# Keys' weights of seven head pairs folded elementwise on VectorE in an attention and expert kernel

## Chip, cores and metric

One Trainium2 chip, 8 cores. Each core works on one element of the batch of 8 with its own copy of the weights; the cores don't exchange anything. The metric is the device time in microseconds of the slowest core, from one launch. A profile shows each engine of one core: PE is TensorE, PEld its weight loads, DVE VectorE, ACT ScalarE, POOL GpSimd, SP SyncE.

## The reference

```python
def layer_norm(x, w, b):                       # over the last axis, 128 wide
    return (x - mean) * rsqrt(var + 1e-5) * w + b

def xcond(x, latents, shift, scale, ...):      # x: context 1601 x 128, latents: 256 x 128
    x = layer_norm(x, ln1_w, ln1_b)
    lat = layer_norm(latents, ln2_w, ln2_b) * (1 + scale) + shift
    q = lat @ Wq.T                             # 16 heads of 64
    k, v = split(concat(x, lat) @ Wkv.T)       # 1601 context rows and 256 latent rows
    out = softmax(q @ k.T / 8) @ v             # per head
    return out @ Wo.T

x = x + xcond(ctx, layernorm(x), cond, cond, ...)
x = x + experts(layernorm(x))                  # router with top 2 of 16, plus shared units
```

The affine map of a norm can be moved into the weights. A context row is rows_in (normalised) times ln1_w plus ln1_b, a latent row is the normalised row times (1 + cond) * ln2_w plus (1 + cond) * ln2_b + cond. The kernel never applies the maps to rows; it multiplies the keys' and values' weights by them instead. It also puts a constant 1 in place of feature 0 of each normalised row (the other 127 determine it, as they sum to zero), so each folded weight has the weight of feature 0 subtracted from the others and the bias term in place of feature 0.

## The kernel before

The attention runs in 8 passes p, one for a pair of heads. A pass has KT = 15 steps k, one for each tile of 128 rows of the 1857 (1601 context, 256 latents). In one step TensorE does the scores of the tile n + LEAD (LEAD is 3) and then the values of tile n. Each is a split product: three fp32r products of 512 columns (L1028, L1029, L1030) from a high and a low part of the operands. Between the two stand the uses of the step, which slot_uses(p) writes out by hand (L104): products whose results go to one of three misc banks of PSUM (MB = 3). The banks are taken strictly in turn, in the order of the list TURNS.

Around TensorE, each step has: ScalarE's exps (L567, L568: the exponential twice, into p32 and rounded into p_hi), GpSimd's p_lo = p32 - p_hi (L496, both operands in SBUF), and on VectorE what empties the misc banks. In pass 0 GpSimd also has rows_low (L479), the low part of the rows in four groups, of which group 1 comes right behind p_lo of tile 2. exps(n) waits for p_lo(n - 3), values(n) for p_lo(n).

VectorE's work for the pass p + 1, spread over pass p:
- queries_out (L778 to L781): q of the pass from a bank to SBUF; in pass 0 at step 0 for pair 1, otherwise at step 9 for pair p + 2.
- weighed_low (L783): behind TensorE's weigh (L1081, which multiplies the keys' weights wk by q) and ScalarE's g_hi, it writes g_lo = misc - g_hi (L775) and frees the two banks. At step 3 in pass 0, at step 13 later.
- maximum (L794): 16 reductions of a bank each, for the shift of the softmax; in pass 0 from step 4 on, later from step 0 of the next pass on.
- shift and latent_shift (L805 to L814): five operations on one row, at step 11 of pass 0 and step 10 of the others. latent_shift(0) comes just ahead of pass 0.

late_low (L889) does p_lo for four late tiles on VectorE. L915 writes a small pattern from two slices of ident near the end.

The keys' weights are folded by TensorE: keys(s, c) (L1057) multiplies the transposed weights of the pairs in KEY_PAIRS[c] by the matrix t1 (context, s = 0) or t2k (latents, s = 1), a 128-column fp32 product for each pair (L1064), into a misc bank, and ScalarE's keys_out (L549) copies the bank to context_keys or over wk_t. Pair 0 is done ahead of all passes, pairs 1 to 3 in pass 0 at steps 1 and 2, pairs 4 to 7 in pass 2 at steps 3 and 4. wk_t has the transposed layout: features on partitions.

Of the kernel before, what the change touches and what calls it, by code (L numbers as in the profile page):

```python
# [79 lines left out]
KEY_PAIRS = [(0, 1), (1, 4), (4, PAIRS)]  # L80
# [23 lines left out]
def slot_uses(p):  # L104

    at = {k: [] for k in range(KT + 1)}
    if p == 0:
        at[0].append(("q", 1))
        at[1].append(("wk", 0, 1))
        at[2].append(("wk", 1, 1))  # L110
        at[3] += [("g", 1, 0), ("g", 1, 1)]
        for j in range(4):
            at[(6, 8, 10, 12)[j]].append(("m2", j))
    else:
        for i in range(2):
            at[3 + i].append(("final", p - 1, i))
    if p == 2:
        at[3].append(("wk", 0, 2))
        at[4].append(("wk", 1, 2))
    if p + 1 < PAIRS:  # L120
        for j in range(16):
            k = 4 + 6 * j // 16 if p == 0 else [0, 0, 1, 1, 2, 2, 3, 4, 5, 5, 6, 6, 7, 7, 8, 8][j]
            at[k].append(("max", p + 1, j))
        at[11 if p == 0 else 10].append(("shift", p + 1))
    if p + 2 < PAIRS:
        at[9].append(("q", p + 2))
        at[13] += [("g", p + 2, 0), ("g", p + 2, 1)]
    if p == PAIRS - 1:
        at[KT] += [("final", p, 0), ("final", p, 1)]
    return at  # L130


FIRST = [("wk", 0, 0), ("lat",), ("q", 0), ("wk", 1, 0), ("g", 0, 0), ("g", 0, 1)]
# [25 lines left out]
def build(nc, a, out):  # L159
    ctx = ExitStack()  # L160
    with ctx:  # L161
# [3 lines left out]
        def sb(name, shape, dt=F32):  # L165
            return ctx.enter_context(nc.sbuf_tensor(name, shape, dt))
# [43 lines left out]
        less_bias = sb("less_bias", [P, 1])  # L210
        m_all = sb("m_all", [P, H, D])
# [68 lines left out]
        wk_in = sem("wk_in")  # L280
        wq_in = sem("wq_in")
# [99 lines left out]
        def _(sp):  # L381
# [10 lines left out]
            sp.dma_start(wk_t[:, P:], a["wk_t"][:, P:]).then_inc(wk_in, 16)  # L392
# [19 lines left out]
        def _(pool):  # L412
# [8 lines left out]
            nc.gpsimd.memset(wk[0][:, :, 0:1], 0.0).then_inc(consts_done, 1)  # L421
# [103 lines left out]
        def _(act):  # L525
# [23 lines left out]
            def keys_out(s, c):  # L549
                lo, hi = KEY_PAIRS[c]  # L550
                first = 1 - s
                take(("wk", s, c), lambda m: [(wk[s][:, lo:hi, first:D], m[:, 0:(hi - lo) * D].rearrange("p (t d) -> p t d", d=D)[:, :, first:D])])
# [30 lines left out]
            def beside(u):  # L583
                if u[0] == "wk":
                    keys_out(u[1], u[2])
                elif u[0] == "m2":
# [43 lines left out]
            keys_out(0, 0)  # L630
# [5 lines left out]
            keys_out(1, 0)  # L636
# [101 lines left out]
        def _(dve):  # L738
# [43 lines left out]

            def weighed_low(p):  # L783
                for h in range(2):
                    c = slice(SX * h, SX * h + SX)
                    low(("g", p, h), g_hi_done, 2 * p + h + 1,
                        lambda m: [(g_lo[p % 2][:, :, c], m.rearrange("p (s n) -> p s n", s=2), g_hi[p % 2][:, :, c])])
# [218 lines left out]
        def _(pe):  # L1006
# [50 lines left out]
            def keys(s, c):  # L1057

                lo, hi = KEY_PAIRS[c]

                def emit(m):
                    for pair in range(lo, hi):
                        weights = wk_t[:, pair * P:pair * P + P] if pair else first_wk
                        ins = mm(m[:, (pair - lo) * P:(pair - lo + 1) * P], weights, (t1, t2k)[s][:], start=True, stop=True)  # L1064
                    return ins
                use(("wk", s, c), emit)
# [14 lines left out]
            def weigh(p):  # L1081
# [113 lines left out]
            def beside(u):  # L1195
                j = u[-1]
                if u[0] == "wk":
                    keys(u[1], j)
                elif u[0] == "m2":
# [25 lines left out]
            keys(0, 0)  # L1225
# [7 lines left out]
            keys(1, 0)  # L1233
# [33 lines left out]
            pe.wait_ge(wk_in, 16)  # L1267
# [106 lines left out]
def laid_out(x, ctx_1024, cond_1024, L0_xcond_ln1_w, L0_xcond_ln1_b, L0_xcond_ln2_w, L0_xcond_ln2_b, L0_xcond_Wq, L0_xcond_Wkv,  # L1374
# [11 lines left out]
        "wk_t": c(L0_xcond_Wkv[:inner].T),  # L1386
# [8 lines left out]
             **repeated} for b in range(CORES)]  # L1395
# [13 lines left out]
```

## Time and profile before

| | us |
|---|---|
| median of 3 runs (lowest to highest) | 291.64 (290.78 to 292.28) |
| the profiled execution | 290.5 |
| its span, slowest core | 288.7 |
| spans of the eight cores | 288.0 to 288.7 |
| busy: TensorE, VectorE, ScalarE, GpSimd | 279.2, 166.2, 188.7, 205.5 |

The table is read so: the span lies 1.8 us under the time of its execution, and that execution 1.1 us under the median. All cores do the same work and agree within 0.3%, so one core can be read for all. TensorE is busy nearly all the time, but that is an average: the first 30 us (norms, transposes, the first maxima) and the last 30 (experts) have other limits than the passes between them. In a timeline row the columns are the start, the busy time, the engine, the line, the operation with output and inputs, and the count of merged operations; what stands in brackets is the idle time ahead and what ended it.

### The profile page before, as it was taken

How to read it: one execution, taken by the hardware profiler on the slowest of the kernel's cores; microseconds unless marked ns; L12 is line 12 of the kernel's file. 1: busy time of each engine (PE TensorE's matmuls, PEld its weight loads, DVE VectorE, ACT ScalarE, POOL GpSimd, SP SyncE). 2: the span in 40 equal slices, each digit the busy share in tenths (PEclk: the TensorE clock that was granted, in tenths of full speed). 3: DMA queues.
4: the chain of work that ended last, by engine and by line, in shares of the span. 5: the costliest groups of instructions: out<-in, count | busy, mean ns of one | idle time of the engine just before them, and what ended most of it. 6: DMA issues, size and time to landing. Idle time of an engine off the chain costs nothing. (4 is left out here: it accounts for less than half of the span.)

```text
span 288.7 us, 4380 instructions; the slowest of 8 cores (288.0 to 288.7 us)
## 1 busy us (share of the span) xinstructions
PE 279.2 (97%) x1463; PEld 226.9 (79%) x1463; DVE 166.2 (58%) x365; ACT 188.7 (65%) x378; POOL 205.5 (71%) x217
## 2 busy tenths in 40 slices
PE   6898999999999999999999999999999999999996
PEld 5576777678877887788778877887888888678995
DVE  4788166556664556466645664665566417347664
ACT  0786975586668566866686568556957797634552
POOL 5965986567877649777777777767698879813563
PEclk9999999999999999999999999999999999999999
DMA  7800002100000000300000000004100000000000
GB/s 159 264 6 0 1 0 74 65 0 2 0 0 2 1 0 13 126 0 1 1 2 0 0 3 0 0 2 165 53 2 0 0 1 3 1 0 0 2 0 20
DMA packets 2404, 7.01 MB, mean 24 GB/s; under 512 B 397, under 2 KB 974, under 8 KB 2254
## 3 DMA queue, kind: packets, MB, share of 16 engines
q1 hardware_dynamic: 2094, 6.53, 7.2%
q8 instruction: 12, 0.20, 0.3%
q10 hardware_dynamic: 288, 0.20, 0.2%
q14 instruction: 10, 0.08, 0.1%
HBM read 6.60 MB, written 0.13 MB: 23 GB/s over the span
## 5 line engine op out<-in xcount | busy, mean ns | idle before, releaser
L496 POOL TENSOR_TENSOR p_lo<-p,p_hi 128x512 fp32r<-128x512 f32 (+1 forms) x116 | 150.6, 1301 | 54.3 <-ACT p_hi L568 44.2
L567 ACT ACTIVATE p<-score 128x512 f32<-128x512 f32 (+1 forms) x120 | 72.0, 600 | 68.6 <-PE score L1030 68.0
L794 DVE TENSOR_REDUCE part_max<-misc 128x1 f32<-128x418 f32 (+1 forms) x128 | 76.8, 638 | 32.5 <-PE misc L1110 21.6
L568 ACT ACTIVATE p_hi<-score 128x512 fp32r<-128x512 f32 (+1 forms) x120 | 71.5, 595 | 0.0
L1028 PE MATMUL o_ps<-p_hi,keys_split 128*128 128x512 f32 (+1 forms) x120 | 51.1, 426 | 0.4 <-POOL p_lo L496 0.3
L1028 PE MATMUL score<-g_hi,keys_split 128*128 128x512 f32 (+1 forms) x120 | 47.8, 399 | 0.6 <-DVE g_hi L805 0.5
L1030 PE MATMUL o_ps<-p_lo,keys_split 128*128 128x512 f32 (+1 forms) x120 | 47.4, 395 | 0.0
L1030 PE MATMUL score<-g_lo,keys_split 128*128 128x512 f32 (+1 forms) x120 | 47.3, 394 | 0.0
L1029 PE MATMUL o_ps<-p_hi,keys_split 128*128 128x512 f32 (+1 forms) x120 | 47.3, 394 | 0.0
L1029 PE MATMUL score<-g_hi,keys_split 128*128 128x512 f32 (+1 forms) x120 | 47.2, 393 | 0.0
L1110 PE MATMUL misc<-keys_split,g_hi 128*128 128x418 f32 (+1 forms) x96 | 32.4, 402 | 0.1
L1028 PEld LDWEIGHTS o_ps<-p_hi,keys_split 128*128 128x128 f32 (+1 forms) x120 | 22.6, 188 | 6.4 <-POOL p_lo L496 2.3
L1028 PEld LDWEIGHTS score<-g_hi,keys_split 128*128 128x128 f32 (+1 forms) x120 | 22.1, 184 | 7.0 <-issue 1.8
L1030 PEld LDWEIGHTS score<-g_lo,keys_split 128*128 128x128 f32 (+1 forms) x120 | 22.1, 184 | 6.1
L1030 PEld LDWEIGHTS o_ps<-p_lo,keys_split 128*128 128x128 f32 (+1 forms) x120 | 22.5, 188 | 5.3
L1029 PEld LDWEIGHTS score<-g_hi,keys_split 128*128 128x128 f32 (+1 forms) x120 | 22.1, 184 | 5.7
L1029 PEld LDWEIGHTS o_ps<-p_hi,keys_split 128*128 128x128 f32 (+1 forms) x120 | 22.7, 189 | 3.1 <-issue 0.5
L775 DVE TENSOR_TENSOR g_lo<-misc,g_hi 128x512 fp32r<-128x512 f32 x16 | 10.3, 686 | 25.3 <-ACT g_hi L536 25.3
L1110 PEld LDWEIGHTS misc<-keys_split,g_hi 128*128 128x128 f32 x96 | 18.0, 189 | 4.6 <-issue 1.0
L521 POOL TENSOR_TENSOR p_lo<-p,p_hi 128x256 fp32r<-128x256 f32 x17 | 12.4, 739 | 8.0 <-ACT p_hi L713 6.3
L821 DVE RECIPROCAL rden<-misc 128x2 f32<-128x2 f32 x14 | 2.4, 171 | 19.1 <-PE misc L1171 19.1
L1217 PE MATMUL o_ps<-filler 128*128 128x512 f32 x38 | 11.8, 453 | 1.4 <-DVE filler L852 1.4
(228 smaller groups left out, 432.8 us busy)
## 6 DMA issues: line engine op xcount, KB each, us to landing
early<-in_units SPq DMA_DIRECT2D x2, 960.0 KB, 5.7
early<-in_units SPq DMA_DIRECT2D x1, 1536.0 KB, 7.4
early<-in_ctx SPq DMA_DIRECT2D x2, 384.0 KB, 5.4
early<-in_wv SPq DMA_DIRECT2D x2, 256.0 KB, 6.8
early<-in_wo_t SPq DMA_DIRECT2D x2, 256.0 KB, 8.9
early<-in_wk_t SPq DMA_DIRECT2D x1, 448.0 KB, 9.4
early<-in_wq_t SPq DMA_DIRECT2D x1, 448.0 KB, 9.9
head<-in_head ACTq DMA_DIRECT2D x1, 130.5 KB, 3.3
```

The source lines that it names most:

```text
L496: nc.gpsimd.tensor_tensor(p_lo[0:k, n % RP, :], p32[0:k, n % R32, :], p_hi[0:k, n % RP, :].bitcast(F32), ALU.subtract).then_inc(lows_done, 1)
L521: nc.gpsimd.tensor_tensor(hidden_lo[:, u % RH, :], hidden[:, u % RH, :], hidden_hi[:, u % RH, :].bitcast(F32), ALU.subtract).then_inc(low_ ...
L567: nc.scalar.activation(p32[0:k, n % R32, :], score[0:k, n % SBANKS, :], ACT.Exp)
L568: nc.scalar.activation(p_hi[0:k, n % RP, :], score[0:k, n % SBANKS, :], ACT.Exp).then_inc(exps_done, 1)
L775: ins = nc.vector.tensor_tensor(dst, src, hi.bitcast(F32), ALU.subtract)
L794: nc.vector.tensor_reduce(part_max[:, part, c:c + 1], misc[:, i, 0:width], AX.X, ALU.max).then_inc(emptied[i], 1)
L821: chain(nc.vector.reciprocal(rden[:], view[:, :, D]))
L1028: mm(dst, lo, x_hi, start=start, stop=False)
L1029: mm(dst, hi, x_hi, start=False, stop=False)
L1030: return mm(dst, hi, x_lo, start=False, stop=stop)
L1110: return mm(m[:, 0:hi - lo], lhs(0), cols_hi[:, lo:hi], start=True, stop=True)
L1217: mm(o_ps[:, bank, :], filler[:, 0:P], filler[:], start=True, stop=True)
```

## The change

The keys' weights of pairs 1 to 7 come in their natural layout (key features on partitions, input features along the row), and the affine map is applied along the row on VectorE. For that the five vectors (cond, ln1_w, ln1_b, ln2_w, ln2_b) are loaded once more, repeated on all 128 partitions (vec_rows, 320 KB). row_vectors makes the latents' factor and the difference of the biases from them; fold_keys does the pairs of one FOLDED group in eight operations. FOLD_AT says when: pairs 1, and 2 and 3, at steps 0 and 1 of pass 0, pairs 4 to 7 at step 11 of pass 1, each ahead of the step's other work on VectorE. TensorE's keys() of those pairs and ScalarE's copies go, and with them four turns of the misc banks. Pair 0 stays as it was. The arithmetic is the same up to rounding.

```diff
-KEY_PAIRS = [(0, 1), (1, 4), (4, PAIRS)]
+FOLDED = [(1, 2), (2, 4), (4, PAIRS)]
+FOLD_AT = [(0, 0), (0, 1), (1, 11)]
...
     if p == 0:
         at[0].append(("q", 1))
-        at[1].append(("wk", 0, 1))
-        at[2].append(("wk", 1, 1))
...
-    if p == 2:
-        at[3].append(("wk", 0, 2))
-        at[4].append(("wk", 1, 2))
...
-FIRST = [("wk", 0, 0), ("lat",), ("q", 0), ("wk", 1, 0), ("g", 0, 0), ("g", 0, 1)]
+FIRST = [("wk", 0), ("lat",), ("q", 0), ("wk", 1), ("g", 0, 0), ("g", 0, 1)]
...
-            sp.dma_start(wk_t[:, P:], a["wk_t"][:, P:]).then_inc(wk_in, 16)
+            sp.dma_start(vec_rows[:, :, :], a["vec_rows"]).then_inc(vec_rows_in, 16)
+            sp.dma_start(wk[1][:, 1:, :], a["wk"][:, 1:, :]).then_inc(wk_in, 16)
...
+            def row_vectors():
+
+                cond, bias1, w2, b2 = (vec_rows[:, i, :] for i in (0, 2, 3, 4))
+                chain(nc.vector.tensor_tensor(bias1, cond, bias1, ALU.subtract))
+                chain(nc.vector.tensor_scalar(cond, cond, 1.0, None, ALU.add))
+                nc.vector.tensor_tensor(w2, cond, w2, ALU.mult)
+                chain(nc.vector.tensor_tensor(b2, cond, b2, ALU.mult))
+                chain(nc.vector.tensor_tensor(b2, b2, bias1, ALU.add))
+
+            def fold_keys(lo, hi):
+
+                n = hi - lo
+                context, latent = (wk[t][:, lo:hi, :] for t in range(2))
+                w1, lat_row, less_row = (vec_rows[:, i:i + 1, :].to_broadcast([P, n, D]) for i in (1, 3, 4))
+                chain(nc.vector.tensor_tensor(context, latent, less_row, ALU.mult))
+                chain(nc.vector.tensor_reduce(first_feature[:, lo:hi], context, AX.X, ALU.add))
+                chain(nc.vector.tensor_tensor(context, latent, w1, ALU.mult))
+                chain(nc.vector.tensor_tensor(latent, latent, lat_row, ALU.mult))
+                for keys in (context, latent):
+                    ins = nc.vector.tensor_tensor(keys[:, :, 1:D], keys[:, :, 1:D], keys[:, :, 0:1].to_broadcast([P, n, D - 1]), ALU.subtract)
+                chain(ins)
+                nc.vector.memset(context[:, :, 0:1], 0.0)
+                nc.vector.tensor_copy(latent[:, :, 0], first_feature[:, lo:hi]).then_inc(keys_folded, 1)
...
             for p in range(PAIRS):
                 at = slot_uses(p)
                 for k in range(KT + 1):
+                    if (p, k) == (0, 0):
+                        dve.wait_ge(vec_rows_in, 16)
+                        row_vectors()
+                        dve.wait_ge(wk_in, 16)
+                    if (p, k) in FOLD_AT:
+                        fold_keys(*FOLDED[FOLD_AT.index((p, k))])
                     for u in at[k]:
...
                 for i, n in banks:
                     pe.wait_ge(emptied[i], n)
+                for c, (first, _) in enumerate(FOLDED):
+                    if p == first:
+                        pe.wait_ge(keys_folded, c + 1)
                 for s in range(2):
-                    for c, (first, _) in enumerate(KEY_PAIRS):
-                        if p == first:
-                            written(("wk", s, c))
+                    if p == 0:
+                        written(("wk", s))
...
-            pe.wait_ge(wk_in, 16)
             pe.wait_ge(wq_in, 16)
```

`chain` adds a wait for the operation itself before VectorE goes on to the next.

## Rows read from the trace of the kernel before

**Rows 1.** The page, busy time of each engine, its share, instructions.
```profile
PE 279.2 (97%) x1463; PEld 226.9 (79%) x1463; DVE 166.2 (58%) x365; ACT 188.7 (65%) x378; POOL 205.5 (71%) x217
```

**Rows 2.** Windows view: stretch, its length, busy time by engine, granted clock, DMA.
```profile
30.00:60.00 30.00, 29.88 (x140) 22.28 (x140) 14.99 (x27) 20.31 (x42) 22.83 (x20) 1.00 0.10 34
```

**Rows 3.** Timeline of TensorE, pass 0, around the first group of keys' products.
```profile
31.80 0.40 PE L1030 MATMUL score<-g_lo,keys_split 128*128 128x512 f32 x1
32.04 0.83 PE L1064 MATMUL misc<-t,early 128*128 128x128 f32 x6
...
32.94 0.39 PE L1029 MATMUL o_ps<-p_hi,keys_split 128*128 128x512 f32 x1
```

**Rows 4.** Timeline of TensorE, pass 2, step 3.
```profile
98.18 1.06 PE L1064 MATMUL misc<-t,early 128*128 128x128 f32 x8
98.99 0.48 PE L1110 MATMUL misc<-keys_split,g_hi 128*128 128x512 f32 x1
```

**Rows 5.** The page, DMA issues: KB each, us to landing.
```profile
early<-in_wk_t SPq DMA_DIRECT2D x1, 448.0 KB, 9.4
```

**Rows 6.** Timeline of VectorE, pass 0, from latent_shift(0) to g_lo.
```profile
28.87 0.68 DVE L814 TENSOR_TENSOR g_lo<-misc,g_hi 1x512 fp32r<-1x512 f32 x1
...
38.07 1.29 DVE L775 TENSOR_TENSOR g_lo<-misc,g_hi 128x512 fp32r<-128x512 f32 x2 [6.87 <-ACT g_hi L536]
```

**Rows 7.** Timeline of VectorE, operations of known sizes.
```profile
30.77 0.42 DVE L781 COPY q<-misc 128x256 f32<-128x256 f32 x1 [1.22 <-PE misc L1079]
...
251.44 0.69 DVE L889 TENSOR_TENSOR p_lo<-p,p_hi 128x512 fp32r<-128x512 f32 x1 [2.35 <-ACT p_hi L568]
...
259.55 0.29 DVE L927 TENSOR_TENSOR y_lo<-misc,y_hi 128x128 fp32r<-128x128 f32 x1 [0.55 <-ACT y_hi L697]
```

**Rows 8.** Timeline of TensorE, pass 0: weigh(1), first and third maximum of pair 1.
```profile
36.27 0.70 PE L1092 MATMUL misc<-q,context_keys 64*128 64x256 f32 x4
...
38.83 0.28 PE L1108 MATMUL misc<-keys_split,g_hi 128*128 128x256 f32 x1
...
39.41 0.39 PE L1108 MATMUL misc<-keys_split,g_hi 128*128 128x256 f32 x1
```

**Rows 9.** Timeline of GpSimd, pass 0.
```profile
29.18 3.77 POOL L496 TENSOR_TENSOR p_lo<-p,p_hi 128x512 fp32r<-128x512 f32 x3 [3.80 <-ACT p_hi L568]
32.91 1.56 POOL L479 TENSOR_TENSOR keys_split<-early,keys_split 128x640 fp32r<-128x640 f32 x1
34.42 5.02 POOL L496 TENSOR_TENSOR p_lo<-p,p_hi 128x512 fp32r<-128x512 f32 x4
```

**Rows 10.** Timeline of GpSimd and of VectorE, 240 to 243 us.
```profile
240.19 1.29 POOL L496 TENSOR_TENSOR p_lo<-p,p_hi 128x512 fp32r<-128x512 f32 x1 [0.54 <-ACT p_hi L568]
241.43 1.47 POOL L505 TENSOR_TENSOR projections<-early,projections 128x384 fp32r<-128x384 f32 x1
...
240.96 1.07 DVE L889 TENSOR_TENSOR p_lo<-p,p_hi 128x512 fp32r<-128x512 f32 x1
241.95 0.98 DVE L915 TENSOR_TENSOR pattern<-ident 128x16 f32<-128x16 f32 x1
```

**Rows 11.** Timeline of GpSimd and of VectorE, 58 to 61 us.
```profile
58.65 1.81 POOL L496 TENSOR_TENSOR p_lo<-p,p_hi 128x512 fp32r<-128x512 f32 x1 [0.76 <-ACT p_hi L568]
...
59.05 0.27 DVE L912 COPY acc<-x_in 128x256 f32<-128x256 f32 x1
```

**Rows 12.** Windows view, the last stretch.
```profile
286.00:288.70 2.70, 0.34 (x3) 0.19 (x2) 0.57 (x2) 0.00 (x0) 0.00 (x0) 0.81 0.17 49
```

**Rows 13.** Timeline of VectorE, GpSimd and TensorE, end of pass 1, start of pass 2.
```profile
86.36 0.68 DVE L814 TENSOR_TENSOR g_lo<-misc,g_hi 1x512 fp32r<-1x512 f32 x1
...
86.22 4.08 POOL L496 TENSOR_TENSOR p_lo<-p,p_hi 128x512 fp32r<-128x512 f32 x3 [0.39 <-ACT p_hi L568]
91.67 2.69 POOL L496 TENSOR_TENSOR p_lo<-p,p_hi 128x512 fp32r<-128x512 f32 x2 [1.37 <-ACT p_hi L568]
...
91.93 0.28 PE L1108 MATMUL misc<-keys_split,g_hi 128*128 128x256 f32 x1
```

More of the change, by code:

```diff
@@ L210, in build @@
         less_bias = sb("less_bias", [P, 1])
+        vec_rows = sb("vec_rows", [P, 5, D])
+        first_feature = sb("first_feature", [P, PAIRS])
         m_all = sb("m_all", [P, H, D])
@@ L280, in build @@
         wk_in = sem("wk_in")
+        vec_rows_in = sem("vec_rows_in")
+        keys_folded = sem("keys_folded")
         wq_in = sem("wq_in")
@@ L420, in _ @@
                                     pattern=[[-1, P]], channel_multiplier=1)
-            nc.gpsimd.memset(wk[0][:, :, 0:1], 0.0).then_inc(consts_done, 1)
+            nc.gpsimd.memset(wk[0][:, 0, 0:1], 0.0).then_inc(consts_done, 1)
             for e in range(E):
@@ L547, in value_weights_out, with keys_out @@
                 nc.scalar.activation(dst, value_bank(j).rearrange("p (t d) -> p t d", d=D), ACT.Copy).then_inc(value_copied, 1)
-            def keys_out(s, c):
-                lo, hi = KEY_PAIRS[c]
+            def keys_out(s):
                 first = 1 - s
-                take(("wk", s, c), lambda m: [(wk[s][:, lo:hi, first:D], m[:, 0:(hi - lo) * D].rearrange("p (t d) -> p t d", d=D)[:, :, first:D])])
+                take(("wk", s), lambda m: [(wk[s][:, 0, first:D], m[:, first:D])])
             def weighed_high(p):
@@ L583, in beside @@
             def beside(u):
-                if u[0] == "wk":
-                    keys_out(u[1], u[2])
-                elif u[0] == "m2":
+                if u[0] == "m2":
                     value_weights_out(2 * VALUE_PARTS + u[1])
@@ L629, in _ @@
             act.wait_ge(consts_done, 1)
-            keys_out(0, 0)
+            keys_out(0)
             i, n = TURNS.turn(("lat",))
@@ L635, in _ @@
             take(("q", 0), lambda m: [(q[:], m[:, 0:SX])])
-            keys_out(1, 0)
+            keys_out(1)
             act.wait_ge(rstd_done, 2)
@@ L1055, in value_weights, with keys @@
                     ins.then_inc(value_multiplied, 1)
[L1057 to L1066, printed above, removed]
+            def keys(s):
+                use(("wk", s), lambda m: mm(m[:, 0:P], first_wk, (t1, t2k)[s][:], start=True, stop=True))
             def turn_rows(j):
@@ L1196, in beside @@
                 j = u[-1]
-                if u[0] == "wk":
-                    keys(u[1], j)
-                elif u[0] == "m2":
+                if u[0] == "m2":
                     pe.wait_ge(t2_done, 1)
@@ L1224, in _ @@
             pe.wait_ge(t1_done, 1)
-            keys(0, 0)
+            keys(0)
             keep_busy(BUSY[1])
@@ L1232, in _ @@
             pe.wait_ge(t2k_done, 1)
-            keys(1, 0)
+            keys(1)
             weigh(0)
@@ L1385, in laid_out @@
         "wq_t": c(L0_xcond_Wq.T),
-        "wk_t": c(L0_xcond_Wkv[:inner].T),
+        "wk": c(np.transpose(L0_xcond_Wkv[:inner].reshape(PAIRS, P, D), (1, 0, 2))),
         "wv": c(np.transpose(L0_xcond_Wkv[inner:].reshape(PAIRS, P, D), (1, 0, 2))),
@@ L1394, in laid_out @@
     return [{"x": c(x[b]), "ctx": c(ctx_1024[b]), "head": c(np.concatenate(head + [np.stack([cond_1024[b]] + norms, axis=1)], axis=1)),
-             **repeated} for b in range(CORES)]
+             "vec_rows": c(np.broadcast_to(np.stack([cond_1024[b]] + norms), (P, 5, D))), **repeated} for b in range(CORES)]
 def kernel(**inputs):
```

## The prediction

> **What bounds the kernel now.** I read the page's busy line first [rows 1]: TensorE is busy 97% of the span. The windows view shows the same inside the eight attention passes: 29.88 of 30 us in the stretch from 30 to 60 us, at the full granted clock [rows 2]. So a product that is taken out there is worth its own time, and anything that makes TensorE wait there is paid in full. The question is therefore which engine becomes late when the work moves. The two places where it lands are pass 0, steps 0 and 1 (about 30 us), and pass 1, step 11 (about 87 us); I read the timeline of each engine there.
>
> **What is removed.** In pass 0, steps 1 and 2, two groups of six 128-column products. The last score product before the first group starts at 31.80, the group at 32.04, the second value product behind it at 32.94 [rows 3]. Products of 512 columns follow one another at 0.235, so without the group the 1.14 from the first to the last of these shrink to 0.47: 0.67 us each, 1.35 us for both (the second group, at 34.11, repeats the pattern). In pass 2, steps 3 and 4, two groups of eight: 98.18 to 98.99, 0.81 us each [rows 4], 1.62 for both. Upper bound of the gain: 2.97 us. The four ScalarE copies of the results go too; ScalarE isn't late there, so they count nothing. The misc banks are taken in turn, and four turns fewer only shift which bank a user gets: each still follows the third user before it, and none of the new neighbours is later than the old. Zero.
>
> **DMA.** One more transfer, vec_rows, 128 x 5 x 128 x 4 = 320 KB, ahead of the keys' and queries' weights. Transfers of this queue land in the order of issue; wk_t lands 9.4 us after its issue [rows 5], at about 14 us, and 320 KB is less than its 448 KB. Nobody needs either before 30 us. Zero, with up to 0.5 us against it if it slows the value weights' transfers that TensorE waits for at 11.7 us.
>
> **What is added in pass 0.** VectorE ends latent_shift(0) at 28.87 + 0.68 = 29.55 and was then almost free until its g_lo at 38.07 [rows 6]. Now it gets row_vectors (five operations of 128 x 128) and fold_keys(1, 2) (five products or subtractions of 128 x 128, one reduction, two tiny ones) before queries_out(1), and fold_keys(2, 4) behind it. By duration alone that looks hidden. A tensor_tensor of 128 x 128 takes 0.29 us, one of 128 x 512 0.69 [rows 7], so 256 wide about 0.42 (an estimate between them); chained, each costs 0.03 more. Row_vectors 1.6, the first fold 2.1, queries_out 0.42 [rows 7]: done at 33.7. TensorE asks for q at weigh(1), 36.27 before [rows 8], 34.92 with the 1.35 saved. Not late.
>
> But all ten of those operations read two operands from SBUF (one, the addition of 1, is a copy-like operation from SBUF to SBUF), which VectorE hardly ever does in this kernel, and GpSimd works without a break from 29.18 to 39.44: seven p_lo products and one rows_low [rows 9]. The only places where the trace shows this pair is late_low (L889) and the spreader's pattern (L915). Alone, L889 takes 0.69 us [rows 7]; beside GpSimd 1.07 [rows 10]. Two readings are possible. A rate: everything costs 1.56 times as much. Or an exclusive turn: GpSimd's p_lo that started at 240.19 ends at 241.48; L889 ends 0.55 later at 242.03; GpSimd's next, started at 241.43, ends at 242.90 (1.47 instead of 0.99); L915, started at 241.95, ends at 242.93, 0.98 us for only 16 columns [rows 10]. A rate can't turn sixteen columns into 0.98 us. Each waits for the other's end, and a waiting one goes next. So I take the turn: per VectorE operation one whole GpSimd operation passes.
>
> The Trainium skill (page "SBUF — State Buffer", sections "SBUF: two separate sides" and "Who interferes with whom") says that a VectorE instruction with two SBUF inputs and a GpSimd instruction that reads SBUF exclude each other for the whole instruction, the second one blocking fully. The trace agrees with it at L915, and by it the result is the slow one below; with a proportional slowdown it would be the 1.56 rival.
>
> The working by turns. After its release a GpSimd p_lo needs 1.14 us: one started at 58.65, took 1.81 and so ended at 60.46, while VectorE's copy ended at 59.32 [rows 11]. After GpSimd's end a VectorE operation needs 0.55 for 512 columns and 0.03 for 16 [rows 10], so about 0.15 for 128. One turn is 1.29 us. Operation 1 (the subtraction) waits for the p_lo that ends at 29.18 + 1.29 = 30.47 and ends at 30.62. Seven more follow, behind p_lo 1 and 2, rows_low (0.3 longer: 1.56 against 1.26 [rows 9]) and p_lo 3 to 6: 30.62 + 7 x 1.29 + 0.3 = 39.95. GpSimd has these seven p_lo at hand, as TensorE gets through its scores 3 to 6 before it blocks. The reduction lies inside a turn. The last two run alone, 0.32 each, then 0.15 of small ones: 40.7; queries_out: 41.1. TensorE reaches weigh(1) at 34.92 and stands for 6.2 us. That swallows the 1.35 saved here.
>
> Next late: fold_keys(2, 4) sits in VectorE's queue ahead of weighed_low(1). GpSimd has run dry by then, as its next input comes from score 7 behind the blocked weigh, so it costs its plain time: six at 0.45 plus 0.2, until 44.0. Then g_lo, two at 0.69 less overlap, 1.29 [rows 6], until 45.3, and TensorE's third maximum product, which stood at 39.41 right behind g_lo [rows 6, 8], stands at 45.35. **+5.9 us.** The nearest bounds: if the two unchained pairs and the addition of 1 don't give way, two or three turns less, +2.5; if GpSimd passes more than one operation per turn, +8.
>
> **The clock.** The trace shows the granted clock at full level, 2.4 GHz, except at the very end: the window from 286 us to the end, in which TensorE works 0.34 of 2.7 us and then has nothing left, shows 0.81 of it [rows 12]. Between two levels that is 1.0 us at 1.2 GHz, behind the last products. A wait of 6.2 us will do this too. How long it stays low no row shows. From weigh(1) to the third maximum is 3.14 us, of which 2.56 to the first maximum are work [rows 8]; at half clock that is 41.15 + 2 x 2.56 = 46.3, and the third maximum 0.5 later at 46.8 instead of 45.35: **+1.4**, between 0 and another 1.4 if a further step runs at half.
>
> **What is added in pass 1.** fold_keys(4, 8), 128 x 512, at step 11. VectorE ends latent_shift(2) at 86.36 + 0.68 = 87.04, and GpSimd has three p_lo in a row from 86.22 [rows 13]. Multiplication 1 waits for the end of the first, 87.51, and ends at 88.06; reduction inside the turn; multiplication 2 behind the second p_lo, 89.2 + 0.55 = 89.75; multiplication 3 behind the third, 90.9 + 0.55 = 91.45; subtraction 1, 92.15; subtraction 2 behind the next p_lo, whose input came at 91.67 before [rows 13], 93.3 + 0.55 = 93.85; small ones 94.05. Only then comes weighed_low(3); its first half is ready at 94.7. TensorE's second maximum product of pass 2 needs that bank and stood at 91.93 [rows 13]: **+2.8 us**, with +1.8 if the two subtractions stay together, +0.3 if nothing gives way (six at 0.72 plus 0.2: 91.55, first half 92.2). GpSimd is held up by some 0.5 us per turn, 2 us in all; its products are used about 3 us after they are made, so TensorE doesn't see it. This idle time may lower the clock as well; I take 0, at most +1.4.
>
> **The sum.** 5.9 + 1.4 + 2.8 - 1.6 = +8.5 us. The profiled execution took 290.5 us around a span of 288.7; it would be 299.0 around 297.2. The median of the runs is 291.64, so I forecast 300.1 us, 2.9% more.
>
> **The rivals.**
> (A) A rate instead of turns, 1.56 times. Row_vectors 2.4 and the first fold 2.8 bring queries_out to 35.2 against the asked 34.92; fold_keys(2, 4) then takes 4.1 until 39.3, the third maximum is at 40.65 instead of 39.41: +1.2. In pass 1 five at 1.1 plus 0.9 give 93.5, first half 94.2: +2.3. Less 1.6: +1.9, 293.5 us. L889's 1.07 alone is for it, L915 against. Chance 0.06.
> (B) The other side: VectorE goes first each time and isn't slowed, GpSimd is. One row is for it: VectorE's copy at 59.05 took an undisturbed 0.27 while the p_lo that had started at 58.65 took 1.81 [rows 11]; it had stood ready in the queue. Against it is L915. Then queries_out is done at 33.7, fold_keys(2, 4) at 36.7, g_lo is as early as ScalarE makes g_hi, and TensorE keeps its 1.35; pass 1 costs 0.3. -1.35 - 1.6 + 0.3 = -2.7: 289.0 us. It decides as soon as VectorE's operations find the port free before GpSimd asks for it. If GpSimd then loses 0.3 us at each of ten operations, value step 3 gives back about 1 us of it (its p_lo ends at 35.7 [rows 9], TensorE would ask at 34.92 + 1.07 = 36.0): 290. Chance 0.09.
> (C) That the work isn't taken off TensorE at all is excluded by the diff: no keys() call is left but those of pair 0.
> What is left, 0.03, is for no change: turns in pass 0 that TensorE reaches later than I think.
>
> **How the numbers follow.** Turns, as summed: 0.82. Its own ends are, in the order of the sum, 2.5 + 0 + 1.8 - 1.6 = +2.7 (294.3) and 8 + 2.8 + 2.8 + 1.4 - 1.6 = +13.4 (305.0). The range of 293.0 to 305.0 holds these and rival A and leaves B out. About 0.5% (1.5 us) is what a measurement of this kernel can tell from no change. Faster than that: B, 0.09. Within: 0.04. Slower: 0.87.
>
> **What would show it.** Right: VectorE's operations of 128 columns on vec_rows and the keys spread 1.3 us apart between 30 and 40 us, each ending just behind a p_lo; TensorE idle from about 35 to 41 us before L1092 with queries_out (a VectorE copy to q) as the releaser, and again for 2 to 3 us near the start of pass 2 with g_lo as the releaser; a granted clock under 1 behind the first. Wrong: the same operations in 0.3 us each while p_lo is running (B), or at 0.45 us each (A). Wrong too if queries_out is on time and the wait is elsewhere. The forecast fails on the high side if the clock stays low for much longer than one step.

## The result and the profile after

| | before | after |
|---|---|---|
| median of 5 runs each, us | 290.93 | 316.81 |
| lowest to highest | 290.54 to 292.28 | 316.70 to 318.38 |
| ratio, 95% interval | 1 | 1.0894 (1.0861 to 1.0927) |
| profiled execution, span of its slowest core | 290.5, 288.7 | 316.7, 314.8 |
| VectorE, GpSimd busy | 166.2, 205.5 | 186.6, 208.0 |

The kernel is 8.9% slower; forecast were 2.9%, in a range up to 305.0. The direction was right and the size was not. The page of the kernel after: the span, the busy line (it answers to [rows 1]), and the granted clock in 40 slices.

```profile
span 314.8 us, 4351 instructions; the slowest of 8 cores (296.7 to 314.8 us)
PE 299.0 (95%) x1435; PEld 244.8 (78%) x1435; DVE 186.6 (59%) x394; ACT 187.3 (59%) x374; POOL 208.0 (66%) x217
PEclk9999968888888888888888888889999999999999
```

Two things are new. The cores differ by 18 us where they agreed within 0.7. And the clock row has a long run of 8s, in which TensorE is as busy as ever. TensorE shows 20 us more of busy time for fewer products: they run slower. The view of the cores, three of the eight rows:

```profile
core: us from the first to the last instruction, mean granted TensorE clock
core 0: 314.5 us, clock 0.893
...
core 2: 296.7 us, clock 0.988
...
core 4: 314.8 us, clock 0.892
```

So the result has two parts, and the cores of one execution separate them. Core 2, the fastest, is 8.0 us above the 288.7 of before, close to the +8.5 forecast. Cores 3, 6 and 7 end at 299.5 to 299.8, some 11 us above it. Core 4 is 18.1 us above core 2. The windows view of core 4 (stretch, length, TensorE busy with its instructions, granted clock, DMA share, GB/s; [rows 2] is the same view of before):

```profile
30.00:35.60 5.60, 5.24 (x23) 1.00 0.01 1
35.60:41.70 6.10, 0.44 (x3) 0.70 0.00 0
41.70:44.80 3.10, 3.10 (x11) 0.50 0.00 0
44.80:49.40 4.60, 4.60 (x25) 1.00 0.00 0
49.40:210.00 160.60, 158.76 (x682) 0.81 0.04 13
212.00:280.00 68.00, 67.58 (x329) 1.00 0.06 24
```

TensorE works at full clock until 35.6, then stands for six microseconds, and the clock falls to its lower level, 1.2 GHz (0.50). It is still there for 3.1 us of work and comes back to full. So far this is the forecast. But 4.6 us later it drops to 0.81 and stays there for some 161 us, though TensorE isn't idle, and then returns by itself in the middle of the same kind of work.

What 0.81 costs can be read from the distance between products of 512 columns. In the kernel before they start 0.23 apart (31.34, 31.57 and 31.80 in the same step as [rows 3]); on core 4 of the kernel after, inside the stretch:

```profile
119.84 0.43 PE L1056 MATMUL o_ps<-p_hi,keys_split 128*128 128x512 f32 x1
...
120.89 0.43 PE L1057 MATMUL score<-g_hi,keys_split 128*128 128x512 f32 x1
```

Four steps in 1.05 us, 0.2625 each. Six such steps at full clock, from 33.79 to 35.18 on this core, take 1.39, 0.232 each. A stretch of 161 us at 0.2625 in place of 0.232 to 0.235 costs 161 x (1 - 0.2335 / 0.2625) = 17.8 us: nearly the whole distance between core 4 and core 2, 18.1. (Core 0, whose passes begin as early as those of core 2, is 17.8 behind it.)

The rest of the story is in the timelines of pass 0, core 4. VectorE first; this answers to the "almost free" stretch between the two groups of [rows 6]:

```profile
29.54 0.68 DVE L836 TENSOR_TENSOR g_lo<-misc,g_hi 1x512 fp32r<-1x512 f32 x1
30.14 0.27 DVE L784 TENSOR_TENSOR vec_rows<-vec_rows 128x128 f32<-128x128 f32 x1
30.45 1.19 DVE L785 TENSOR_SCALAR vec_rows<-vec_rows 128x128 f32<-128x128 f32 x1
31.67 1.28 DVE L786 TENSOR_TENSOR vec_rows<-vec_rows 128x128 f32<-128x128 f32 x1
32.88 1.38 DVE L787 TENSOR_TENSOR vec_rows<-vec_rows 128x128 f32<-128x128 f32 x1
34.30 1.55 DVE L788 TENSOR_TENSOR vec_rows<-vec_rows 128x128 f32<-128x128 f32 x1
...
39.69 1.23 DVE L800 TENSOR_TENSOR context_keys<-context_keys 128x127 f32<-128x127 f32 x1
40.84 0.28 DVE L800 TENSOR_TENSOR early<-early 128x127 f32<-128x127 f32 x1
...
41.23 0.41 DVE L779 COPY q<-misc 128x256 f32<-128x256 f32 x1
...
44.44 1.29 DVE L773 TENSOR_TENSOR g_lo<-misc,g_hi 128x512 fp32r<-128x512 f32 x2
```

GpSimd beside it (it answers to [rows 9]), and TensorE (to [rows 8]):

```profile
29.85 4.26 POOL L497 TENSOR_TENSOR p_lo<-p,p_hi 128x512 fp32r<-128x512 f32 x3 [3.80 <-ACT p_hi L568]
34.07 1.62 POOL L480 TENSOR_TENSOR keys_split<-early,keys_split 128x640 fp32r<-128x640 f32 x1
35.65 5.13 POOL L497 TENSOR_TENSOR p_lo<-p,p_hi 128x512 fp32r<-128x512 f32 x4
...
35.64 0.40 PE L1058 MATMUL score<-g_lo,keys_split 128*128 128x512 f32 x1
41.70 1.22 PE L1115 MATMUL misc<-q,context_keys 64*128 64x256 f32 x4 [5.66 <-DVE q L779]
```

An operation of 128 columns takes 0.9 to 1.6 us while GpSimd works and 0.28 as soon as GpSimd has run dry (40.84); the reduction among them takes 0.29. Eight of the ten have a turn to wait for, and their ends lie 1.26 to 1.31 apart, with 1.59 where rows_low passes. The q copy is the releaser of TensorE's 5.66 us wait.

On the numbers below: some cores of a chip show the 0.81 stretch and others don't, so executions of one kernel can be 18 us apart; ratios with an interval leave out those in which the dies differ, and where such executions matter their times are given singly. In 24 executions of the kernel before that stood beside the experiments no core's clock was under 0.998.

### The profile page after: what moved, and what is told of

It reads as the page before. It is cut to its first block and busy times, and to the rows that moved or that the text cites. A ratio compares the mean times of both kernels' runs of the same rounds, so it can differ in the third digit from the quotient of the medians.

```text
span 314.8 us, 4351 instructions; the slowest of 8 cores (296.7 to 314.8 us)
## 1 busy us (share of the span) xinstructions
PE 299.0 (95%) x1435; PEld 244.8 (78%) x1435; DVE 186.6 (59%) x394; ACT 187.3 (59%) x374; POOL 208.0 (66%) x217
## 5 line engine op out<-in xcount | busy, mean ns | idle before, releaser
L497 POOL TENSOR_TENSOR p_lo<-p,p_hi 128x512 fp32r<-128x512 f32 (+1 forms) x116 | 153.0, 1322 | 77.5 <-ACT p_hi L568 71.8
L1056 PE MATMUL o_ps<-p_hi,keys_split 128*128 128x512 f32 (+1 forms) x120 | 54.5, 454 | 0.8 <-POOL p_lo L497 0.7
L1056 PE MATMUL score<-g_hi,keys_split 128*128 128x512 f32 (+1 forms) x120 | 50.3, 419 | 0.5 <-DVE g_hi L827 0.5
L1057 PE MATMUL o_ps<-p_hi,keys_split 128*128 128x512 f32 (+1 forms) x120 | 50.4, 420 | 0.0
L1057 PE MATMUL score<-g_hi,keys_split 128*128 128x512 f32 (+1 forms) x120 | 50.2, 418 | 0.0
L1058 PE MATMUL score<-g_lo,keys_split 128*128 128x512 f32 (+1 forms) x120 | 50.1, 418 | 0.0
L1058 PE MATMUL o_ps<-p_lo,keys_split 128*128 128x512 f32 (+1 forms) x120 | 50.1, 417 | 0.0
L1133 PE MATMUL misc<-keys_split,g_hi 128*128 128x418 f32 (+1 forms) x96 | 34.5, 426 | 0.1
L1056 PEld LDWEIGHTS o_ps<-p_hi,keys_split 128*128 128x128 f32 (+1 forms) x120 | 24.9, 208 | 7.9 <-POOL p_lo L497 3.6
L1056 PEld LDWEIGHTS score<-g_hi,keys_split 128*128 128x128 f32 (+1 forms) x120 | 24.3, 203 | 6.8 <-issue 1.5
L1058 PEld LDWEIGHTS o_ps<-p_lo,keys_split 128*128 128x128 f32 (+1 forms) x120 | 24.9, 208 | 5.3
L1058 PEld LDWEIGHTS score<-g_lo,keys_split 128*128 128x128 f32 (+1 forms) x120 | 24.3, 203 | 5.7
L1057 PEld LDWEIGHTS score<-g_hi,keys_split 128*128 128x128 f32 (+1 forms) x120 | 24.3, 202 | 5.6
L1057 PEld LDWEIGHTS o_ps<-p_hi,keys_split 128*128 128x128 f32 (+1 forms) x120 | 25.1, 209 | 3.2 <-issue 0.6
```

The lines of the kernel that those rows point to most:

```text
L497: nc.gpsimd.tensor_tensor(p_lo[0:k, n % RP, :], p32[0:k, n % R32, :], p_hi[0:k, n % RP, :].bitcast(F32), ALU.subtract).then_inc(lows_done, 1)
L1056: mm(dst, lo, x_hi, start=start, stop=False)
L1057: mm(dst, hi, x_hi, start=False, stop=False)
L1058: return mm(dst, hi, x_lo, start=False, stop=stop)
L1133: return mm(m[:, 0:hi - lo], lhs(0), cols_hi[:, lo:hi], start=True, stop=True)
```

## The experiments

The theory after the result: the idle wait of pass 0 makes the clock fall, and its return to full while the kernel runs densely is followed by the 0.81 stretch. The rivals: the 0.81 stretch comes from the new work itself (VectorE's extra load), or has nothing to do with the change. And for the wait: exclusive turns, or a mere slowdown.

**1. The waits filled with products.** The kernel after, with products on a constant operand (filler) in place of TensorE's idleness. They write a bank of PSUM that the kernel also uses, so they wait until it is free (the two wait_ge lines). All else, VectorE's turns too, is unchanged.

```diff
                 elif u[0] == "max":
+                    if (u[1], j) == (3, 1):
+                        pe.wait_ge(o_read[1], 3)
+                        keep_busy(12)
                     maxima(u[1], j)
...
                 elif u[0] == "g" and j == 0:
+                    if u[1] == 1:
+                        pe.wait_ge(value_copied, 2 * VALUE_PARTS)
+                        keep_busy(26)
                     weigh(u[1])
```

> The changed kernel with TensorE kept busy in its two new waits: 26 products of 128 x 512 on a constant ahead of weigh(1) in pass 0, and 12 ahead of the second maximum product of pass 2. All of the VectorE work, its turns with GpSimd and the longer way through TensorE stay. Theory G (the gap in TensorE's work starts the low clock, also the long stretch at 0.81 of it): no stretch under full clock on any core, span about 288.7 + 8 = 297 us on all cores, some 299 us. Theory V (the added work on VectorE beside GpSimd, or the added transfer, makes the chip hold the clock at 0.81): the stretch of some 160 us at 0.81 stays on some cores, 315 us or more.

Measured: 299.02 us, ratio 1.0271 (1.0246 to 1.0297), all cores of all four executions within 295.5 to 297.3 at a clock of at least 0.998. TensorE's timeline, core 2:

```profile
35.95 6.11 PE L1244 MATMUL o_ps<-filler 128*128 128x512 f32 x26
41.98 0.70 PE L1115 MATMUL misc<-q,context_keys 64*128 64x256 f32 x4
```

TensorE gets q as late as before (41.70 there), and the same VectorE work is done. Only the idleness is gone (of the second wait 1.43 us are left), and with it the fall of the clock and the 0.81 stretch: 17.8 us. This kernel also measures about what the rest of the change costs by itself, +7.9 us against the 291.10 of before beside it; some 0.6 us of that are the products of pass 2, which outlast the wait (the pass takes 32.46 us here and 31.82 on core 2 of the kernel after).

**2. The wait alone, in the kernel before.** Seventeen reductions in VectorE's queue ahead of queries_out(1), none of which has two SBUF operands; nothing of the change.

```diff
                 for k in range(KT + 1):
+                    if (p, k) == (0, 0):
+                        for _ in range(17):
+                            chain(nc.vector.tensor_reduce(idle_max[:], filler[:].bitcast(F32), AX.X, ALU.max))
                     for u in at[k]:
```

> The kernel before with nothing of the change: only 17 chained reductions of a constant (128 x 512, one operand in SBUF, 0.69 us each) ahead of queries_out(1) on VectorE, which make TensorE wait some 6 us for q at weigh(1). Theory G: the clock falls in the gap, rises again, and falls to 0.81 for some 160 us on some cores; slowest core 288.7 + 6 + 18 = 312 us or more, cores without the 0.81 stretch about 296 us. Theory V: only the gap and a short fall, all cores about 296 us, 298 us of time.

Measured: 318.62 us, ratio 1.0957 (1.0923 to 1.0991). Between four and eight cores of each of six executions have a mean clock of about 0.893; the others end at 295 to 298. TensorE's timeline and a stretch of the windows view of core 0 (here with the busy time of all five engines ahead of the clock):

```profile
41.98 1.22 PE L1096 MATMUL misc<-q,context_keys 64*128 64x256 f32 x4 [5.89 <-DVE q L782]
...
50.00:200.00 150.00, 149.99 (x652) 123.00 (x652) 76.79 (x144) 88.65 (x168) 96.72 (x79) 0.81 0.05 14
```

The change isn't needed for the stretch, a wait of 5.9 us is enough. With experiment 1 the cause is shown from both sides: the wait taken out of the kernel after, and put into the kernel before. The rival that blames VectorE's load falls by both.

**3. One operand in PSUM.** The kernel after, with the second operand of row_vectors and of the folds of pairs 1 to 3 read from a PSUM bank: same number and sizes of operations, same order. VectorE has to wait for that bank first, and starts them at 32.27. This leaves out the right values of these three pairs' keys.

```diff
+                if lo < 4:
+                    row = o_ps[:, 1, 0:n * D].rearrange("p (t d) -> p t d", d=D)
+                    chain(nc.vector.tensor_tensor(context, latent, row, ALU.mult))
+                    chain(nc.vector.tensor_reduce(first_feature[:, lo:hi], context, AX.X, ALU.add))
...
```

> The changed kernel with row_vectors, fold_keys(1, 2) and fold_keys(2, 4) reading their second operand from a PSUM bank in place of SBUF (same number and sizes of operations; the folded values of pairs 1 to 3 are not those of the reference, since the bank holds something else). VectorE starts them some 1.4 us later, as it has to wait for that bank. Pass 1 stays as in the changed kernel. By turns on the SBUF port: each operation of 128 columns takes 0.28 us beside p_lo, queries_out ends at about 36 us in place of 41.2, TensorE's wait ahead of weigh(1) is under 1.5 us, no fall of the clock in pass 0 and no stretch at 0.81: about 293 us. If the slowness of these operations came from their number or size: still 1.2 us each and 315 us.

Measured: 295.63 us, ratio 1.0146 (1.0113 to 1.0179). VectorE's timeline, GpSimd's and TensorE's, core 1:

```profile
32.59 0.29 DVE L787 TENSOR_TENSOR vec_rows<-vec_rows,o_ps 128x128 f32<-128x128 f32 x1
...
29.80 3.79 POOL L497 TENSOR_TENSOR p_lo<-p,p_hi 128x512 fp32r<-128x512 f32 x3 [3.81 <-ACT p_hi L568]
...
36.10 0.70 PE L1129 MATMUL misc<-q,context_keys 64*128 64x256 f32 x4 [0.51 <-DVE q L779]
```

The same operations beside the same GpSimd work take 0.29 us and not 0.9 to 1.6, and GpSimd's three p_lo take 3.79 and not 4.26. So for these operations the turns hang on the second SBUF operand, not on their number or size, and both sides lose by them. One SBUF operand is not always safe: the addition of 1, which has only that and writes to SBUF, took 1.19 us in the kernel after (30.45), while the 17 reductions of experiment 2 took 12.20 us beside a working GpSimd, 0.72 each, and so had no turn to wait for. The wait in pass 0 shrinks from 5.66 to 0.51. The time is 2.6 us above the 293 expected: the wait at the start of pass 2, still there, makes the clock fall in its turn (to half for 3.4 to 6.8 us, on all eight cores of the profiled execution). Two of the five executions, 312.12 and 312.71, had two cores with the 0.81 stretch after this wait.

**4. Only the late part of the change.** Pairs 1 to 3 by TensorE as before, pairs 4 to 7 on VectorE.

```diff
-FOLDED = [(1, 2), (2, 4), (4, PAIRS)]
-FOLD_AT = [(0, 0), (0, 1), (1, 11)]
+FOLDED = [(4, PAIRS)]
+FOLD_AT = [(1, 11)]
+KEY_PAIRS = [(0, 1), (1, 4)]
...
```

> One part of the change alone: pairs 1 to 3 folded by TensorE products as before, only pairs 4 to 7 elementwise at step 11 of pass 1, with row_vectors at step 1 of pass 0 where VectorE waits for g_hi anyway. No wait of 6 us in pass 0. Left are the wait of 3.5 us at the start of pass 2 (profile of the changed kernel, core 2), the short fall of the clock there on some cores (some 3 us) and the 1.6 us saved in pass 2. Theory G: no 0.81 stretch if a gap of 3.5 us is too short or followed by too little, about 291 + 2 to 5 = 293 to 296 us. If the elementwise work itself brought the 0.81 stretch: 310 us.

Measured: 295.05 us, ratio 1.0134 (1.0099 to 1.017), and one execution of four at 313.13 with six cores at about 0.897. TensorE's list of waits, core 1, and the windows around the wait:

```profile
PE misc L1146 <- DVE g_lo L780: 3.5, 1, 3.5
...
86.00:90.00 4.00, 4.00 (x21) 2.84 (x20) 3.86 (x6) 3.46 (x7) 3.89 (x3) 1.00 0.00 0
90.00:100.00 10.00, 6.48 (x24) 5.27 (x23) 7.84 (x11) 3.94 (x8) 4.01 (x4) 0.73 0.01 2
```

(The first row is read so: 3.5 us of waiting in total, once, 3.5 the longest.) The fold of four pairs is by itself a loss of 3.9 us: -1.6 of products saved, +3.5 of waiting, which leaves 2.0 for the clock. The prediction gave it +1.2 and 0 to +1.4 for the clock. In the profiled execution core 3 kept 1.00 through the same wait and ended at 289.6, 1.2 above the median core of before (288.4); the other seven, whose clock fell, ended at 291.3 to 292.8. In the kernel after the clock fell behind this wait on cores 3, 6 and 7, which is why they end 3 us behind core 2; core 2 kept 1.00 through it.

**5. The same arithmetic on GpSimd.** If two engines take turns whenever both read SBUF in this way, the work belongs on the one that already has the turn: an engine doesn't wait for itself. All multiplications and subtractions go to GpSimd, in pieces between its p_lo products; VectorE keeps one reduction (one operand) a group.

```diff
-FOLDED = [(1, 2), (2, 4), (4, PAIRS)]
-FOLD_AT = [(0, 0), (0, 1), (1, 11)]
+FOLDED = [(1, 2), (2, 4), (4, 6), (6, PAIRS)]
+FEATURE_AT = [(0, 0), (0, 11), (2, 11), (3, 11)]
+POOL_FOLDS = {8: [(1, 0)], 10: [(1, 1)], 11: [(1, 2)], 12: [(1, 3), (1, 4)], 34: [(2, 0)], 35: [(2, 1)], 36: [(2, 2)], 37: [(2, 3)],
+              38: [(2, 4)], 49: [(3, 0)], 50: [(3, 1)], 53: [(3, 2)], 54: [(3, 3)], 55: [(3, 4)]}
...
+                if i == 0:
+                    if c:
+                        pool.wait_ge(keys_folded, c)
+                    chain(nc.gpsimd.tensor_tensor(product_row[:, 0:n, :], latent, less_row, ALU.mult))
+                elif i == 1:
+                    chain(nc.gpsimd.tensor_tensor(context, latent, w1, ALU.mult))
...
```

> A version that keeps the change's saving on TensorE and avoids its waits: the products and subtractions of the fold go to GpSimd, where they can't exclude its own p_lo, and VectorE does only the reduction, which reads one operand. Row_vectors at 19 to 21 us and pair 1 at 25 to 29 us, where GpSimd was idle, the others one operation of 256 columns (0.73 us) between two p_lo each, pairs 4 and 5 in pass 2, pairs 6 and 7 in pass 3. If the saved products are worth their time and nothing else is late: 291 - 3 = 288 us (0.990). If p_lo comes late for TensorE because of the inserted operations: 290 to 292. If even short gaps bring the clock down: over 292.

Measured: 288.72 us (287.99 to 289.06, six runs) beside 291.27; ratio 0.991 (0.9892 to 0.9927). It is faster than both kernels, by 0.9% than the one before. The page's busy line, and GpSimd's timeline on core 2:

```profile
PE 278.3 (97%) x1435; PEld 225.6 (79%) x1435; DVE 167.0 (58%) x369; ACT 186.4 (65%) x374; POOL 220.0 (77%) x246
...
25.68 0.45 POOL L490 TENSOR_TENSOR product_row<-early,vec_rows 128x128 f32<-128x128 f32 x1
...
47.44 0.73 POOL L492 TENSOR_TENSOR context_keys<-early,vec_rows 128x256 f32<-128x256 f32 x1
```

GpSimd is slower at these than VectorE alone (0.73 for 256 columns against 0.42) and it is already the second busiest engine (14.5 us more now), but TensorE waits for it no longer than 0.3 us at a time, and no pass is longer than before. TensorE stays at full clock in all executions. Engine and place were changed together (row_vectors and pair 1 run ahead of pass 0, the late pairs in passes 2 and 3), so what each of the two gives isn't separated.

**6 to 8. How long a wait must be.** The edit of experiment 2 with 13 and with 15 reductions, and with 13 in pass 3. The second and the third of these edits:

```diff
+                    if (p, k) == (0, 0):
+                        for _ in range(15):
+                            chain(nc.vector.tensor_reduce(idle_max[:], filler[:].bitcast(F32), AX.X, ALU.max))
...
+                    if (p, k) == (3, 9):
+                        for _ in range(13):
```

> As e2_gap6 with 13 reductions in place of 17: TensorE waits some 3 us for q at weigh(1) in the kernel before. If the long stretch at 0.81 follows every fall of the clock, it comes here too on the cores whose clock falls (310 us or more); if it follows only a long gap, the slowest core is at 288.7 + 3 + up to 2 = 294, about 296 us. The profile of the changed kernel has cores whose clock fell in a wait of 3.5 us in pass 1 without it.

> As e2_gap6 with 15 reductions: TensorE waits some 4.5 us at weigh(1) in the kernel before, between the wait of 3 us, behind which the clock only fell for a few us (296.4 us), and the one of 6 us, behind which it went to 0.81 for 161 us (318.6). If what counts is how long the clock has been at its lower level before the full work comes back, this one goes to 0.81 on some cores in some runs: 298 us on undisturbed executions, 314 to 317 on the others. If there is a sharp bound above 4.5 us: 298 us in all.

> The kernel before with a wait of some 6 us of TensorE in pass 3 (13 reductions ahead of queries_out(5) at step 9) in place of pass 0. If any gap of that length is followed by the 0.81 stretch, it starts some 5 us behind it here too, lasts 160 us, and the time is 291 + 6 + 18 = 315 us or, should the attention end first, a little less. If only the early part of the program is sensitive (or a gap that all cores reach close together): 297 to 299 us.

The wait of each, from TensorE's timeline of the kernel with 13 reductions (core 5), of the one with 15 (core 4), and of the one in pass 3 (core 7):

```profile
39.63 1.23 PE L1096 MATMUL misc<-q,context_keys 64*128 64x256 f32 x4 [3.00 <-DVE q L782]
```

```profile
40.47 1.23 PE L1096 MATMUL misc<-q,context_keys 64*128 64x256 f32 x4 [4.44 <-DVE q L782]
```

```profile
149.88 0.76 PE L1032 MATMUL score<-g_hi,keys_split 128*128 128x512 f32 x1 [5.99 <-DVE g_hi L806]
```

| wait, where | executions | time, us | cores with the 0.81 stretch |
|---|---|---|---|
| 3.0, pass 0 | 4 | 296.37, ratio 1.0172 (1.0151 to 1.0193) | none in 4 |
| 4.4, pass 0 | 6 | 316.77 | 4 or 6, in 6 of 6 |
| 5.9, pass 0 | 6 | 318.62 | 4 to 8, in 6 of 6 |
| 6.0, pass 3 | 4 | 300.77, 300.82, 315.07, 315.12 | 2, in 2 of 4 |

All four make the clock fall to half on most or all cores; the stretch at 0.81 follows only some of these falls. With 3.0 us of wait the kernel loses 5.1 us, and six of the eight cores of the profiled execution show the fall. With 4.4 us the stretch is there every time, and lasts as long as with 5.9: its length doesn't go by the wait's. One of the executions with 4.4 us went to 329.58, its cores 0 to 3 at 0.81 to 0.83 on the mean of the whole span. On cores 2 and 3 that mean is 0.812: by an estimate from it, at most some 10 of their 327 us can have been at full clock, so 0.81 was there before the wait, which comes some 36 us into the span. What started it on these two cores stays open; in no other execution is a core's mean under 0.888. In pass 3 a wait as long as that of pass 0 brings it in half of the executions. What decides it beyond the wait's length stays open.

**9. Only the first wait filled.** Experiment 1 without its twelve products ahead of the maxima of pass 2, so that the wait of 3.5 us is back.

```diff
                 elif u[0] == "g" and j == 0:
+                    if u[1] == 1:
+                        pe.wait_ge(value_copied, 2 * VALUE_PARTS)
+                        keep_busy(26)
                     weigh(u[1])
```

> The changed kernel with the 26 filling products in pass 0 only; the wait of 3.5 us at the start of pass 2 stays empty. Against e1_fill (299.0 us, both filled) this prices what the clock takes in pass 1 alone: TensorE waits as long in both, so the difference is the fall of the clock there, 1 to 3 us at half clock. Expected 300 to 302 us, with a chance of a single execution at 0.81 on some cores. If the clock were no matter in pass 1: 299 us.

Measured: 317.88, 317.63, 299.9, 317.39, 318.4 and 317.44 us. In five of the six two to four cores have a mean clock of 0.899. A miss of the expectation in those five. TensorE's timeline behind the wait in the one at 299.9, core 4, at half clock (the products 0.43 apart):

```profile
100.86 0.58 PE L1131 MATMUL misc<-keys_split,g_hi 128*128 128x256 f32 x1 [3.53 <-DVE g_lo L773]
...
101.88 0.63 PE L1057 MATMUL o_ps<-p_hi,keys_split 128*128 128x512 f32 x1
102.30 0.63 PE L1058 MATMUL o_ps<-p_lo,keys_split 128*128 128x512 f32 x1
```

So the second wait alone, which the forecast priced at 2.8 us with 0 for the clock and at most 1.4, can start the stretch as well: in five of six executions here, in two of five in experiment 3, in one of four in experiment 4. To mend the kernel after, both waits must go or be filled.

## Why the prediction failed in size and held in direction

**The clock, +1.4, "between 0 and another 1.4": the step that failed.** What it priced did happen, and a little smaller. It counted how far half clock pushes the third maximum product past the end of g_lo. On core 2 of the kernel after, VectorE and TensorE:

```profile
43.44 1.29 DVE L773 TENSOR_TENSOR g_lo<-misc,g_hi 128x512 fp32r<-128x512 f32 x2
...
46.00 0.29 PE L1131 MATMUL misc<-keys_split,g_hi 128*128 128x256 f32 x1
```

G_lo ends at 44.73 and the product starts at 46.00, 1.3 later; on core 4 it is 0.5 (46.19 behind 45.73). Pass 0 as a whole says the same: 36.31 us on core 2, and 35.11 in experiment 1 at full clock, 1.2 less. But the step took the half clock for all that a wait can do to the clock. What stands in its place is a second drop, to 0.81, 4.6 us after the clock was back, for 161 us: +18 us on the cores that have it, and on a chip whose slowest core sets the time some core had it in every execution. The prediction said that it would fail on the high side if the clock stayed low for long; it gave that no term and no chance, as it had no row of a wait in mid-kernel to take one from. The one row it had showed 0.81 too, and was read as a mean of the two levels over 2.7 us [rows 12]. For that row the reading is right: finer windows of the same trace show 1.00 up to 287.6 and 0.50 from 288.0 on. A stretch of 161 us at 0.81 is no such mean, as its products follow one another at an even 0.2625.

The Trainium skill (page "TensorE: Matmul & The Clock Gate", section "Part 1: The HAM clock gate") has a third clock beside the two: a peak-current limiter that puts a die at 13/16 of the clock once three of its cores run dense products. The level agrees with the 0.81 here. The rest of the rule doesn't fit these traces as it stands: the kernel before runs densely on eight cores at 1.00 throughout, experiment 1 too, the affected cores come in pairs (cores 0, 1, 4 and 5 in the profiled execution) and not by die, and the stretch ends although the load goes on. For these points the measurement decides; whether what is seen is that limiter isn't shown.

**Removed products, -1.35 and -1.6: right.** Where the stall doesn't hide them, in experiment 5, TensorE's 512-column products follow one another without a break, and weigh(1) comes at 34.41, 1.86 before the 36.27 of [rows 8]; 0.50 of that is the pass's earlier start, leaving 1.36. Pass 2, from shift to shift on core 2, goes from 29.90 to 28.11 us: 1.79. Of the 1.36 only 0.64 is left at the end of pass 0, since TensorE then asks for g_hi before ScalarE has made it. Rival B counted the whole 1.35. The 0.64 and the 1.79 make 2.4 of the 2.6 us that version 5 gains.

**DMA, 0: right.** The first shift of the passes stands at 25.76 after and at 25.77 before on the median of the eight cores; the transfer of vec_rows delays nothing. (Single cores begin up to 1 us later, such as core 4 here at 26.78.)

**Turns in pass 0, +5.9: right in kind, 0.4 too large.** Eight turns, the count of the sum, 1.26 to 1.31 us apart (forecast 1.29), one with rows_low 0.3 longer. They aren't the same eight: the first operation ran in 0.27, and the ninth waited. That the count came out is so in part luck. The copy to q ended at 41.64 (forecast 41.1), and TensorE stood for 5.66 us (6.2). The fold of pairs 2 and 3 found GpSimd dry, as forecast, and ended at 44.3 (44.0). Pass 0 as a whole grew on core 2 from 29.57 to 36.31 us, +6.7, against 5.9 + 1.4 = 7.3; by experiment 1 some 5.5 of that are the turns and 1.2 the clock.

**Turns in pass 1, +2.8: right in kind, 0.7 too small.** VectorE's timeline on core 2, and TensorE behind it:

```profile
93.33 1.08 DVE L795 TENSOR_TENSOR context_keys<-early,vec_rows 128x512 f32<-128x512 f32 x1
...
95.16 0.93 DVE L797 TENSOR_TENSOR context_keys<-early,vec_rows 128x512 f32<-128x512 f32 x1
96.13 1.67 DVE L798 TENSOR_TENSOR early<-early,vec_rows 128x512 f32<-128x512 f32 x1
97.83 0.69 DVE L800 TENSOR_TENSOR context_keys<-context_keys 128x508 f32<-128x508 f32 x1
98.43 1.75 DVE L800 TENSOR_TENSOR early<-early 128x508 f32<-128x508 f32 x1
100.23 1.10 DVE L803 COPY early<-first_feature 128x4 f32<-128x4 f32 x1
...
101.24 1.28 DVE L773 TENSOR_TENSOR g_lo<-misc,g_hi 128x512 fp32r<-128x512 f32 x2
...
101.97 0.39 PE L1131 MATMUL misc<-keys_split,g_hi 128*128 128x256 f32 x1 [3.53 <-DVE g_lo L773]
```

The five large operations went as worked out, four of them slowed. The "small ones", priced at 0.2, were not small: a copy of four columns took 1.10 us. Pass 2 grew by 1.9 us (29.90 to 31.82) where 2.8 - 1.6 = 1.2 was forecast. "I take 0" for the clock here held on core 2 of the kernel after, and neither on its cores 3, 6 and 7 nor in experiments 3, 4 and 9.

**The rivals.** A rate of 1.56 (rival A) would have put the operations at 0.45; most took 1.2 to 1.6. VectorE first (rival B) is seen in one operation of ten, at 30.14. Turns were the right choice, and the sum without the clock's second drop, 291.64 + 8.5 = 300.1, is what core 2 shows: its span is 8.0 above that of before. That it is so near is in part luck: pass 0 grew by 0.6 less than forecast and pass 2 by 0.7 more. The range, though, took its upper end from turns and at most one more step at half clock in each of the two passes.

## What to carry to other kernels

A VectorE operation with two SBUF operands, put beside a GpSimd that works without a break, costs up to one GpSimd operation each (here 7 of 9 did at 128 columns, 4 of 5 at 512); give such work to GpSimd itself, or take one operand from PSUM. And a wait of several microseconds on TensorE in a kernel that runs dense on all cores is not priced by its length: here 3 us cost 5, and 4.4 to 6 us early in the kernel cost 26 to 28. Before work is moved off TensorE for 3 us of gain, make sure that no wait of its size can open in its place; if one must, independent products in it (experiment 1) keep the clock.

## What the runs showed that was not expected

- A granted clock of 0.81 for 161 us, after a wait, a fall to half and a return to full, while TensorE was busy all the time. It came on two, four, six or eight cores of a chip, always in whole pairs (0 and 1, 2 and 3, 4 and 5, 6 and 7). Why it lasts that long, why it takes some cores and not others, and what besides the wait's length decides it, is open.
- At 0.81 the products are only 12% slower (0.2625 against 0.2335), not 23% (1 / 0.81). At half clock they start 0.43 apart, which is 512 / 1.2 GHz, one column a cycle. By the same working, an estimate, 512 columns take 0.213 us at 2.4 GHz, less than the 0.23 between their starts, and 0.263 at 0.81, which is their whole distance.
- A 128 x 4 copy from SBUF to SBUF on VectorE waits for a GpSimd operation too (1.10 us), while copies of one and two columns beside a working GpSimd took 0.15 and 0.31 in experiment 3.
- The first operation of row_vectors waited for no turn on any of the eight cores (0.27 us, at 30.14 on core 4). It was queued unchained behind another, but so was the one at 32.88, and that took 1.38. Why stays open.
